# Four graph layers on one core: two first-stage products joined, eight wave rows as one split product, and a new order of all engines

**Trace summary.** One profiled execution on the slowest core, in us unless ns is written; L12 is line 12 of the kernel. 1 busy time (PEld: TensorE's weight loads), 2 busy tenths in 40 slices (PEclk: granted clock), 3 DMA queues, 4 the chain that ended last, 5 costly groups with the idle time before them and its releaser, 6 DMA issues.

```text
span 1164.0 us, 21048 instructions
## 1 busy us (share of the span) xinstructions
PE 1099.1 (94%) x6992; PEld 970.9 (83%) x6992; DVE 957.2 (82%) x2876; ACT 917.4 (79%) x1970; POOL 622.3 (53%) x652
## 2 busy tenths in 40 slices
PE   4999999788999999999999999999999999999876
PEld 3999988677888888888888888888888888888755
DVE  5998833257888989989999999989999899998964
ACT  3887855366888888888888888888888888888764
POOL 2333300125677666666666666666666666666541
PEclk9999999799999999999999999999999999999988
DMA  4666579712111111111111111112211111110000
GB/s 135 217 212 214 196 213 305 222 46 86 53 56 55 56 56 56 56 56 56 56 55 57 55 56 56 56 57 70 69 60 66 66 57 56 65 37 20 19 10 18
DMA packets 70268, 99.20 MB, mean 85 GB/s; under 512 B 6672, under 2 KB 28304, under 8 KB 70160
## 3 DMA queue, kind: packets, MB, share of 16 engines
q1 hardware_dynamic: 70160, 97.87, 26.3%
HBM read 63.76 MB, written 34.08 MB: 84 GB/s over the span
## 4 chain that ended last, share of the span: by engine, by line
PE 66%; ACT 10%; DMA 9%; DVE 6%; SPq 3%; POOL 2%; issue 2%; POOLq 0%; DVEq 0%; ACTq 0%
PE bank L447 23%; DMA message<-message_dram 8%; PE bank L476 8%; PE bank L464 6%; PE bank L466 6%; PE bank L465 6%; PE bank L453 5%; PE bank L497 2%; PE bank L495 2%; POOL h_less_n L1431 1%; PE bank L552 1%; PE bank L554 1%; PE bank L559 1%; PE bank L564 1%; DVE norm2b_bias L1156 1%
## 5 line engine op out<-in xcount | busy, mean ns | idle before, releaser
L447 PE MATMUL bank<-weights,silu 128*128 128x128 f32 x1024 | 138.1, 280 | 4.5 <-ACT perceptron L837 4.5
L447 PEld LDWEIGHTS bank<-weights,silu 128*128 128x128 f32 x1024 | 129.8, 196 | 8.3 <-DVE silu L1254 3.1
L1431 POOL TENSOR_TENSOR h_less_n<-h,candidate 128x512 f32<-128x512 f32 x32 | 41.3, 1290 | 157.2 <-ACT candidate L962 157.2
L1414 POOL TENSOR_TENSOR h_lo<-h,h_hi 128x512 fp32r<-128x512 f32 x32 | 43.1, 1348 | 76.2 <-ACT h_hi L852 76.2
L842 ACT ACTIVATE h<-x,norm_bias,norm_scale 128x128 f32<-128x128 f32 x128 | 52.8, 483 | 23.2 <-DVE norm_bias L1259 23.2
L1427 POOL TENSOR_TENSOR perceptron<-perceptron,rms_wide 128x512 f32<-128x512 f32 x32 | 52.4, 1636 | 26.0 <-ACT perceptron L925 26.0
L464 PE MATMUL bank<-h_hi,weights_hi 128*128 128x512 f32 (+1 forms) x128 | 56.8, 444 | 8.4 <-POOL h_lo L1414 7.3
L476 PE MATMUL bank<-weights,h_col 128*128 128x256 f32 x256 | 62.5, 388 | 0.5 <-ACT h_col L921 0.5
L476 PE MATMUL bank<-weights,h 128*128 128x256 f32 x256 | 60.9, 381 | 1.8 <-ACT h L884 1.8
L907 ACT ACTIVATE h2nn<-h,norm2b_bias,norm2b_scale 128x128 f32<-128x128 f32 x128 | 52.7, 483 | 11.8 <-DVE norm2b_bias L1156 11.8
L1450 POOL TENSOR_TENSOR masked<-masked,adj 128x512 f32<-128x512 f32 x32 | 53.5, 1672 | 11.2 <-ACT masked L848 11.2
(11 more groups left out here) (261 smaller groups left out, 4046.3 us busy)
## 6 DMA issues: line engine op xcount, KB each, us to landing
adj_rows<-in_adj_rows_dram SPq DMA_DIRECT2D x34, 256.0 KB, 3.7
y_dram<-y_out SPq DMA_DIRECT2D x34, 256.0 KB, 3.3
x_first<-in_x_dram SPq DMA_DIRECT2D x32, 256.0 KB, 2.9
h_dram<-h_first SPq DMA_DIRECT2D x32, 256.0 KB, 2.8
message_dram<-told SPq DMA_DIRECT2D x32, 256.0 KB, 2.0
h<-h_dram SPq DMA_DIRECT2D x32, 256.0 KB, 2.7
y_main<-y_dram SPq DMA_DIRECT2D x32, 256.0 KB, 4.6
adj<-in_adj_dram SPq DMA_DIRECT2D x32, 256.0 KB, 4.4
```

The source lines that it names most:

```text
L447: last = pe.matmul(out[:, b, :], lhs(b), rhs(b), start=start and b == 0, stop=stop, skip_group_check=True)
L1431: pool.tensor_tensor(h_less_n[:, :, :], h0[g % 3][:, :, :], candidate[:, :, :], ALU.subtract).then_inc(h_less_n_ready, 1)
```

**Old kernel.**

| what | value |
|---|---|
| time, median of 3 | 1173.74 us (1171.57 to 1180.03) |
| the profiled execution's own time | 1166.5 us |
| its span | 1164.0 us |
| PE, PEld, DVE, ACT, POOL busy over the span | 94%, 83%, 82%, 79%, 53% |
| 35 to 100 us (stage 1): PE, DVE, ACT busy of 65 us | 65.00, 58.64, 53.15 |
| 500 to 700 us (stage 3): PE, DVE, ACT busy of 200 us | 198.09, 183.59, 173.92 |
| PE's granted clock in those two stretches | 1.00, 1.00 |
| 35 to 100 us: adds of `told` | 16 groups, so 4.06 us for a group |
| 506.1 to 673.8 us: six turns between seven loads of `y_rest` | 27.95 us for a turn |

**Reference program.**

```python
def _L0_gnn_ref(x, mask, ...):            # x here is relu(layernorm(x)), 128 x 128 x 128
    xc = jnp.transpose(x, (0, 2, 1))
    h = _bn(_conv1d(xc, conv1_w, 0), ...); h = jax.nn.relu(h)       # 1 tap: a 128x128 product
    h = _bn(_conv1d(h, conv2_w, 8), ...)                            # 17 taps, done here by waves
    x_conv = jnp.transpose(jax.nn.relu(h + xc), (0, 2, 1))
    s = x @ w_se.T + b_se                                           # 3 columns
    dist = ...squares of differences of s...
    A = jnp.exp(-dist) * mask
    msg = jax.nn.relu(x @ w_msg.T + b_msg)                          # a 128x128 product of the same x
    x_nmp = jnp.einsum('bnm,bmd->bnd', A, msg)
    gi = concat([x_conv, x_nmp]) @ w_ih.T + b_ih; gh = x @ w_hh.T + b_hh
    ...                                                             # GRU gates
def _L1_gnn_ref(...): ...   # adj @ (x @ theta) with degree scales, gate, elu
def _L2_gnn_ref(...): ...   # layer norm, adj @ h @ W_rel + h @ W_root, relu
def _L3_gnn_ref(...): ...   # (eps I + adj) @ x, a 128-512-128 perceptron with RMS norm and silu
```

**Patch.** Stage 1: the weights of the first convolution and of the messages stand side by side, and one product of 256 columns for each graph takes the place of two of 128. DVE adds the biases in halves of two graphs: four instructions of 256 elements for two of 512. The pieces of the stage have new lags, and PE runs 39 turns, not 38.

```diff
-                    per_graph(bank[6], lambda b: h_first[g % 3][:, b, :], lambda b: conv1_scaled[:, :]).then_inc(conv1_done, 1)
...
-                    per_graph(bank[0], lambda b: h_first[g % 3][:, b, :], lambda b: weight("msg")).then_inc(message_done, 1)
...
+                    two_products(bank[7], h_first[g % 3], first_weights[:, :, :], 0).then_inc(first_done, 1)
+                    if g.past(1): pe.wait_ge(c1_summed, g.steps(2, 2, 1))
+                    two_products(bank[1], h_first[g % 3], first_weights[:, :, :], 2).then_inc(first_done, 1)
...
-                    dve.tensor_tensor(told[g % 2][:, :, :], bank[0][:, :, :], row("msg"), ALU.add).then_inc(told_summed, 1)
...
-                    dve.tensor_tensor(c1n[g % 2][:, :, :], bank[6][:, :, :], conv1_bias[:, :].unsqueeze(1).to_broadcast([P, PER, P]), ALU.add).then_inc(c1_summed, 1)
...
+                    dve.tensor_tensor(c1n[g % 2][:, 2:4, :], bank[1][:, 0:PER:2, :], conv1_bias[:, :].unsqueeze(1).to_broadcast([P, 2, P]), ALU.add).then_inc(c1_summed, 1)
...
+                    dve.tensor_tensor(c1n[g % 2][:, 0:2, :], bank[7][:, 0:PER:2, :], conv1_bias[:, :].unsqueeze(1).to_broadcast([P, 2, P]), ALU.add).then_inc(c1_summed, 1)
...
+                    dve.tensor_tensor(told[g % 2][:, 0:2, :], bank[7][:, 1:PER:2, :], row("msg")[:, 0:2, :], ALU.add).then_inc(told_summed, 1)
+                    dve.wait_ge(first_done, g.steps(2, 2))
+                    dve.tensor_tensor(told[g % 2][:, 2:4, :], bank[1][:, 1:PER:2, :], row("msg")[:, 2:4, :], ALU.add).then_inc(told_summed, 1)
```

```diff
-                    sp.dma_start(y_rest[g % 2][:, :, :], d_y[P:LENGTH, PER * g.n:PER * (g.n + 1), :]).then_inc(rest_loaded[g % 2], 16)
...
+                    for k in range(3):
+                        sp.dma_start(y_rest[g % 2][k * REST:(k + 1) * REST, :], d_rest[PER * g.n:PER * (g.n + 1), :, :].rearrange("g c o -> (g c) o")).then_inc(rest_loaded[g % 2], 16)
...
-                    per_graph(bank[3], lambda b: y_rest[g % 2][:, b, :], lambda b: waves_rest[:, :], start=False).then_inc(conv2_done, 1)
...
+                    pe.matmul(bank[6][:, :, :], rest_parts[:, :], rest_waves[:, :, :], start=False, stop=True, skip_group_check=True).then_inc(conv2_done, 1)
...
+                    act.activation(rest_parts[:, :], y_rest[g % 2][:, :], ACT.Copy).then_inc(rest_hi_ready, 1)
...
+                    dve.tensor_tensor(rest_parts[2 * REST:, :], y_rest[g % 2][2 * REST:, :], rest_parts[2 * REST:, :].bitcast(F32), ALU.subtract).then_inc(rest_lo_ready, 1)
```

The order of all engines in stage 3 is another, with other lags and banks; PE runs 36 turns, not 37. The transfers of a turn were and are issued by SyncE in this order:

```diff
-  message(t-3), h0(t) [waits for h_less_n of t-3], x_in(t-2), adj(t-1) [waits for conv_rel], y_main(t), y_rest(t-1), out(t-7)
+  x_in(t-2), y_main(t-2), message(t-1), out(t-7) [waits for result], adj(t-2), h0(t) [waits for h_less_n of t-3], y_rest(t-1) three times
```

(`x_in`, `message`, `adj` and `y_main` now have no wait of their own after the first: what stands ahead of them in SyncE's list holds them.) On PE the message product and its neighbours moved from the turn after the distances to the same turn:

```diff
-                g = t.back(1)
...
-                    pe.wait_ge(message_loaded[g % 3], g.transfers(3))
-                    pe.wait_ge(masked_ready, g.upto())
-                    per_graph(bank[2], lambda b: message[g % 3][:, b, :], lambda b: masked[:, b, :]).then_inc(nmp_done, 1)
...
+                g = t.back(0)
+                if g.real:
+                    pe.wait_ge(message_loaded[g % 3], g.transfers(3))
+                    pe.wait_ge(masked_ready, g.upto())
+                    per_graph(bank[7], lambda b: message[g % 3][:, b, :], lambda b: masked[:, b, :]).then_inc(nmp_done, 1)
```

More of the change, by code:

```diff
@@ L310, in graph_layers @@
[L310 to L314, removed]
@@ L363, in turn1 @@
                     sp.dma_start(taps[g % 3][:, :], d_taps[:, g.n, :]).then_inc(taps_loaded[g % 3], 16)
-                g = t.back(6)
+                g = t.back(5)
                 if g.real:
@@ L367, in turn1 @@
                     sp.dma_start(d_h0[:, g.n, :, :], h_first[g % 3][:, :, :]).then_inc(h_stored[g % 3], 16)
-            turns(turn1, GROUPS, 7)
+                g = t.back(6)
+                if g.real:
+                    sp.wait_ge(told_ready, g.upto())
+                    sp.dma_start(d_message[:, g.n, :, :], told[g % 2][:, :, :]).then_inc(m_stored[g % 2], 16)
+            turns(turn1, GROUPS, 6)
             def turn2(t):
@@ L382, in turn2 @@
                     sp.wait_ge(y_out_ready, g.upto())
-                    sp.dma_start(d_y[4 * g.n:4 * g.n + 4, :, :].rearrange("c g o -> g c o"), y_out[g % 3][:, :, :]).then_inc(y_stored[g % 3], 16)
+                    sp.dma_start(wave_rows(g), y_out[g % 3][:, :, :]).then_inc(y_stored[g % 3], 16)
             turns(turn2, STEPS, 1)
             def turn3(t):
-                g = t.back(3)
+                g = t.back(2)
+                if g.real:
+                    if g.first:
+                        sp.wait_ge(y_done, STEPS)
+                        sp.wait_ge(rows_summed, STEPS)
+                    sp.dma_start(x_in[g % 3][:, :, :], d_x[:, g.n, :, :]).then_inc(x_loaded[g % 3], 16)
+                    if g.first:
+                        sp.wait_ge(y_done, STEPS)
+                        sp.wait_ge(rows_summed, STEPS)
+                        for k in range(3): sp.wait_ge(y_stored[k], 16 * len(range(k, STEPS, 3)))
+                    sp.dma_start(y_main[g % 2][:, :, :], d_y[0:P, PER * g.n:PER * (g.n + 1), :]).then_inc(y_loaded[g % 2], 16)
+                g = t.back(1)
                 if g.real:
@@ L393, in turn3 @@
                     sp.dma_start(message[g % 3][:, :, :], d_message[:, g.n, :, :]).then_inc(message_loaded[g % 3], 16)
+                g = t.back(7)
+                if g.real:
+                    sp.wait_ge(result_ready, g.upto())
+                    sp.dma_start(d_out[:, g.n, :, :], result[:, :, :]).then_inc(stored, 16)
+                g = t.back(2)
+                if g.real:
+                    if g.first:
+                        sp.wait_ge(y_done, STEPS)
+                        sp.wait_ge(rows_summed, STEPS)
+                    sp.dma_start(adj[g % 4][:, :, :], d_adj[:, g.n, :, :]).then_inc(adj_loaded[g % 4], 16)
                 g = t.back(0)
@@ new lines, in turn3 @@
+                g = t.back(4)
+                if g.real:
+                    pe.wait_ge(silu_ready, g.steps(1, 4))
+                    pe.wait_ge(hid_ready, g.steps(3, 3))
+                    per_graph(bank[3], lambda b: silu[0][:, b, :], lambda b: weight("W2", P, 0 * P), start=True, stop=False)
+                g = t.back(1)
+                if g.real:
+                    pe.wait_ge(gru_steps, g.steps(2, 2))
+                    turned(bank[2], gru).then_inc(gru_turned, 1)
+                g = t.back(0)
@@ new lines, in turn3 @@
+                if g.real:
+                    pe.wait_ge(h3_ready, g.upto())
+                    per_graph(bank[1], lambda b: h3[:, b, :], lambda b: adj_eps[:, b, :]).then_inc(agg_done, 1)
+                g = t.back(0)
+                if g.real:
+                    split_product(bank[0][:, :, :], "hh", 0 * P, h0_hi[g % 2][:, :, :], h0_lo[g % 2][:, :, :], stop=False)
+                g = t.back(4)
+                if g.real:
+                    pe.wait_ge(silu_ready, g.steps(3, 4))
+                    per_graph(bank[3], lambda b: silu[2][:, b, :], lambda b: weight("W2", P, 2 * P), start=False, stop=False)
@@ L735, in _ @@
+                g = t.back(4)
+                if g.real:
+                    pe.wait_ge(silu_ready, g.steps(4, 4))
+                    per_graph(bank[3], lambda b: silu[1][:, b, :], lambda b: weight("W2", P, 1 * P), start=False, stop=False).then_inc(out_1_done, 1)
+            turns(turn3, GROUPS, 4)
         @block.scalar
@@ L785, in turn1 @@
                     if g.past(3): act.wait_ge(h_stored[g % 3], g.transfers(3, 3))
[L786 to L790 removed]
+                    act.activation(h_first[g % 3][:, :, :], bank[2][:, :, :], ACT.Relu).then_inc(h_first_ready, 1)
                 g = t.back(0)
@@ L888, in turn3 @@
                     for b in range(PER):
-                        last = act.activation(square[:, b, :], bank[0][:, b, :], ACT.Copy, accum_out=square_sum[:, b:b + 1])
+                        last = act.activation(square[:, b, :], bank[6][:, b, :], ACT.Copy, accum_out=square_sum[:, b:b + 1])
                     last.then_inc(square_summed, 1)
@@ L933, in turn3 @@
                     act.activation(silu[0][:, :, :], hidden[0][:, :, :], ACT.Tanh, scale=half_rms[:, 0:1]).then_inc(silu_tanh_ready, 1)
+                g = t.back(1)
+                if g.real:
+                    act.wait_ge(gates_done, g.steps(2, 4))
+                    act.activation(candidate[:, :, :], bank[0][:, :, :], ACT.Tanh, bias=gate_bias[:, 0:1], scale=0.5).then_inc(gate_steps, 1)
                 g = t.back(3)
@@ L1051, in scale_waves, with make_blocks, finish_blocks @@
                 dve.tensor_scalar(waves_out[:, 0:2], waves_in[:, 0:2], 1.0 / LENGTH, None, ALU.mult).then_inc(waves_scaled, 1)
+                dve.wait_ge(waves_scaled, 1)
+                dve.tensor_copy(rest_table[:, :, :], waves_out[:, P:LENGTH].unsqueeze(1).to_broadcast([P, 3 * PER, LENGTH - P]))
+                for k in range(3):
```

(72 more changed lines are left out.)

660 lines of the change are left out of this document (293 added, 367 removed).

**Predicted.** PE was taken to bound stages 1 and 3. From 1173.7 us: less 21 (split product), 7 (message waits) and 2 (one PE turn less), plus 4 (stage 1), about 1148 us, range 1130 to 1170 us.

**Outcome.** Slower: a run takes 0.84% more time than it did.

The changed kernel took 1183.93 us (median, 1182.74 to 1185.41), the kernel before 1173.58 us on the same chip: a ratio of 1.0084, 95% interval 1.0047 to 1.012. It became slower by 10 us, where 26 us less were forecast.

A forecast was written before the change was run, and what follows sets the result against it.

The forecast's parts named there:

- PE bounds stage 3, 198.09 of 200 us busy: Stage 3: PE, busy 198.09 of 200 us at full clock, sets the time, with DVE second at 92%.
- The split product removes 0.66 us from each turn, 21 us in all: Stage 3: one fp32r product (0.23 us) replaces four small float32 products (0.89 us), saving 21 us over 32 groups.
- Half of the 13.7 us of waits for messages come back: PE's message waits, 13.7 us in all: message loads behind loads that needn't wait, issued earlier, win back 7 us.
- One PE turn less saves 2 us: PE's turns: one turn less was counted as 2 us saved.
- Stage 1 costs 4 us, since VectorE becomes as full as PE: Stage 1: four bias adds for two cost DVE 0.34 us more per group, making it as full as PE; 4 us charged.
- The way to the other side: Stage 3's new order makes PE wait about 1 us in 32 turns, stage 1 DVE-bound, 10 us: 1195 us; chance 0.06.

**Why the prediction was wrong.**

**The main cause.** The change gave stage 3 an order of the engines in which the turn is closed by a loop over PE, VectorE and ScalarE, and put one product of VectorE (hidden 1 by `rms_wide`) 0.16 us behind GpSimd's `masked` product, on that loop. It takes 1.65 us there instead of 0.7 us in 20 of 23 turns, and in the other three the silu behind it takes 1.77 us. With VectorE's statistics of `x1` moved ahead of it, so that the two no longer meet, and nothing else touched, the changed kernel went from 1183.9 to 1160.5 us (from 1.0084 to 0.991 of the kernel before, 20 us). The turn of the changed kernel is 28.58 us and was 27.91; without the meeting it is 27.63 us. A second stretched group of VectorE on the loop, `h1n` against GpSimd's `h_lo`, was not the cause: in the kernel of 1160.5 us it is still there in 23 of 24 turns, and PE does not wait for it; and with GpSimd held back until `h1n` was done, and nothing else changed, the kernel took 1181.6 us. The Trainium skill, "SBUF — State Buffer", section "Who interferes with whom", says that a VectorE instruction with two inputs in SBUF contends with a GpSimd instruction that reads SBUF, that what they contend for is held exclusively, and that the order of issue decides which one is held up. The trace agrees: `masked`, the first, kept its 1.27 us, and the product, the second, ended 0.54 us after `masked` did, a little less than the 0.68 us that it takes elsewhere.

**"PE bounds stage 3, 198.09 of 200 us busy": wrong, and the step on which the rest stood.** The kernel before was bound by another loop: candidate, GpSimd's `h_less_n`, SyncE's issues one after the other, the messages' landing, PE's message product. The prediction saw that the message load stood just ahead of the load that waits for `h_less_n`, and not that the next turn's message load stands behind that one and the five issued after it. The chain of the kernel before showed it (start us, length us):

```profile
531.34 1.30 POOL h_less_n L1431
...
532.65 0.32 SPq L401
...
534.82 0.35 SPq L433
...
535.21 4.98 DMA message<-message_dram
...
540.23 1.16 PE bank L447 x8
```

With the messages issued one turn earlier, ahead of that burst, and nothing else changed, the kernel before fell to 1152.1 us and its turn from 27.91 to 27.27 us. A small instruction of VectorE on that loop, `norm2b_bias` over 128x4, came back from 0.84 to 0.15 us along with it, as it no longer met GpSimd's `h_lo`, and no run gives its share of the gain by itself; PE was then busy for 200.00 of 200 us. PE's busy share hid the wait because the ends of its products are modelled: PE's own row has 1.8 us of waiting for messages between 500 and 700 us, but the row of its weight loads has more:

```profile
PEld bank L447 <- DMA message<-message_dram: 4.6, 7, 1.2
```

4.6 us over seven turns are 0.66 us a turn, and 27.91 - 0.66 = 27.25 us is the turn that the kernel has with the messages early (27.27 us). The Trainium skill, "Perfetto Trace Analysis", section "Identifying the Most-Contended Engine", says that the busy share of the products is no good measure of how near PE is to its roofline, and names that of the weight loads as one to use. Here the products rose from 198.09 to 200.00 of 200 us and the loads from 173.79 to 178.91 when the wait was taken away, 1% against 3%, and the turn fell by 2.3%, so the trace agrees.

**"The split product removes 0.66 us from each turn, 21 us in all": right as work, wrong as time.** Put alone into the kernel before, it made that 5 us slower (1177.7 us): PE's wait for messages became 0.89 us a turn. Two more loads went into the burst ahead of the messages, which landed sooner, and VectorE's `mix` now met a product of GpSimd (1.77 us instead of 0.69 us); what added the rest stays open. In the changed kernel putting the four old products back cost 4.4 us. Only where PE really set the turn did it pay: with the messages early, the kernel took 1152.1 us without the split product and 1139.4 us with it, 13 us of the 21; PE's wait for `gru`, 8.1 us in 24 turns, is the one that is left, and may hold the rest.

**"Half of the 13.7 us of waits for messages come back": too small, and on the wrong scale.** All of them went, 6.2 us of them in the start of stage 3, before 330 us. What the wait was worth is not its total in PE's row but the distance to the next bound: with the messages early alone the kernel before took 0.984 of its time, 19 us less.

**"One PE turn less saves 2 us"** was not shown by any run.

**"Stage 1 costs 4 us, since VectorE becomes as full as PE": wrong in sign.** Two adds of 692 and 674 ns became four of 407 to 415 ns, 0.29 us more for a group; VectorE was busy 61.53 of 65 us where it had been 58.64, 0.18 us more for a group and not 0.34, and it stayed off the path: the last messages of the stage were stored 1.5 us earlier. That joining removes next to nothing from PE held: PE is busy for all of the 65 us between 35 and 100 us in both kernels, and the stores of the messages follow each other every 3.84 us with the joined products and every 3.88 us without.

**The way to the other side** had been named, a new order that makes PE wait about 1 us in each turn, with 1195 us. PE's three new waits are 51.5 us in all, 1.4 us a turn in the middle of stage 3; the 10 us more that it charged for stage 1 did not come. It was given a chance of 0.06: the prediction looked in the kernel before for waits that could be won back, and at no length or distance that a new order could make worse. That the two engines can hold each other up was in the kernel before as well: an addition of VectorE (`elu_pos`, L1191) took 1.65 us there and 0.69 us with the messages early.

**What to carry to other kernels.**

In a pipeline of engines with fixed lists the turn is the longest loop from one turn to the next, and no busy share names it: follow the chain through one whole turn, and take a piece of work for saved only if it lies on that loop. When a wait of PE is small but comes in every turn, look at the wait of its weight loads, and try what it costs to take it away, before counting on PE's work. After any reordering compare each instruction's length with its length elsewhere: those that had doubled here had met GpSimd, and a move of one place in a list can be worth more than the work that the change saves. Look for the instruction that runs at the moment of the stretch, piece by piece: the group `h1n` began beside one instruction of GpSimd and was held up by the next. And a loop moves: two of eight runs took a wait away and gained nothing or lost, as the next piece of the list was held in its place.

**What the hardware showed that was not expected.**

A product of VectorE that starts 0.16 us behind one of GpSimd, both over 128x512 with two inputs in SBUF, takes 1.65 us instead of 0.68 us and ends 0.54 us behind it. A small instruction is held up as well: in the kernel before, VectorE's `norm2b_bias` over 128x4, started 0.46 us behind GpSimd's `h_lo` over 128x512, took 0.83 us instead of 0.15 us and ended 0.02 us behind it, and in the changed kernel a piece of `h1n` over 128x128, started 0.10 us behind `h_lo`, took 1.29 us instead of 0.33 us. Not every instruction of GpSimd does it: the other three pieces of `h1n` ran beside its power over 128x4 elements (1.01 us) and kept their 0.33 to 0.34 us. Adding 256 elements from a bank takes 414 ns and 512 take 692 ns, so two halves are 136 ns longer than one whole. And eight transfers that SyncE issues in a row hold up the ninth for 3.67 us.
